# An attention kernel with relative positions: TensorE's loop written out, full-width corner products, jobs dealt by weight

## What was changed

TensorE's program for the seven middle groups is written out instead of looped; the other engines keep their loops. A corner is now loaded three times, one below the other (96 partitions), turned by one VectorE transpose per chunk, and split by GpSimd into three bf16 parts; the product takes a constant bf16 matrix `pick` (96 by 128) as weights and the parts as 32 moving columns, and writes all 128 rows of the bank. `plan` deals jobs out by weight rather than by count.

```diff
-        side = sb("side", [P, 2, HG * TPC, HP], F32)
+        side = sb("side", [HP * PARTS, 2, HG * TPC, HP], F32)
+        corner = sb("corner", [HP * PARTS, 2, HG * TPC, HP], F32)
+        cparts = sb("cparts", [HP * PARTS, 2, 2, HG * TPC, HP], BF16)
+        pick = sb("pick", [HP * PARTS, 2, P], BF16)
...
-        def plan(counts, *runs):
-
-
+        def weight(job):
+
+            if job[0] == "m":
+                return 7 if row_pieces(job[2], job[4])[1] is None else 11
+            return {"d": 2, "w": 11, "t": 17, "r": 6}[job[0]]
+
+        def plan(*runs):
 
             jobs = [(o, at + i, job) for o, at, js in runs for i, job in enumerate(js)]
-            steps = []
-            for i in range(QT):
-                k = counts[min(i, len(counts) - 1)]
-                if 1 < len(jobs) <= k and jobs[-1][2][0] == "r":
-                    k = len(jobs) - 1
-                steps.append([jobs.pop(0) for _ in range(min(k, len(jobs)))])
-            assert not jobs, jobs
+            total, done = sum(weight(j[2]) for j in jobs), 0
+            steps = [[] for _ in range(QT)]
+            for one in jobs:
+                steps[min(done * QT // total, QT - 1)].append(one)
+                done += weight(one[2])
             return steps
 
-        PLAN_B = plan([4, 4, 5, 5, 6], (0, AT_B + K1, JB[K1:]), (0, AT_C, JC[:EARLY]))
-        PLAN_B0 = plan([6], (0, AT_B + len(JWT), JB0), (0, AT_C, JC[:EARLY]))
-        PLAN_C1 = plan([4, 5, 5], (0, AT_C + EARLY, JC[EARLY:LATE]))
-        PLAN_C2 = plan([5], (0, AT_C + LATE, JC[LATE:]), (1, AT_A, JA[:AHEAD]))
-        PLAN_C2_END = plan([5], (0, AT_C + LATE, JC[LATE:]))
-        PLAN_A = plan([4] * 8 + [5], (1, AT_A + AHEAD, JA[AHEAD:]), (1, AT_B, JB[:K1]))
+        PLAN_B = plan((0, AT_B + K1, JB[K1:]), (0, AT_C, JC[:EARLY]))
+        PLAN_B0 = plan((0, AT_B + len(JWT), JB0), (0, AT_C, JC[:EARLY]))
+        PLAN_C1 = plan((0, AT_C + EARLY, JC[EARLY:LATE]))
+        PLAN_C2 = plan((0, AT_C + LATE, JC[LATE:]), (1, AT_A, JA[:AHEAD]))
+        PLAN_C2_END = plan((0, AT_C + LATE, JC[LATE:]))
+        PLAN_A = plan((1, AT_A + AHEAD, JA[AHEAD:]), (1, AT_B, JB[:K1]))
...
+                if last or qc:
+                    hold(s_corner, val(go, QC, qc))
+                for j in range(PARTS):
+                    sp.dma_start(side[HP * j:HP * j + HP, 0, :, :],
+                                 bass.AP(edge.tensor, edge.offset, [[SIDE, HP], [P * SIDE, HG * TPC], [1, HP]])).then_inc(s_side, 16)
+                    sp.dma_start(side[HP * j:HP * j + HP, 1, :, :],
+                                 bass.AP(skew.tensor, o + (P - HP) * PITCH + P, [[PITCH, HP], [SPAN, HG * TPC], [1, HP]])
+                                 ).then_inc(s_side, 16)
...
-                for h in (2 * pair, 2 * pair + 1):
-                    for qt, rows, place, pick in ((kt + 1, P - HP, 0, 0), (kt - 1, 0, P - HP, P - HP)):
-                        if TPC * qc <= qt < TPC * (qc + 1):
-                            place += P * qt - CH * qc
-                            mm = pe.matmul(st[rows:rows + HP, h, place:place + HP], side[:, qc % 2, TPC * h + qt - TPC * qc, :],
-                                           ident[:, pick:pick + HP], start=False, stop=True, skip_group_check=True,
-                                           tile_position=(0, rows))
+                for edge, qt in enumerate((kt + 1, kt - 1)):
+                    if TPC * qc <= qt < TPC * (qc + 1):
+                        place = P * qt - CH * qc + edge * (P - HP)
+                        for h in (2 * pair, 2 * pair + 1):
+                            mm = pe.matmul(st[:, h, place:place + HP], pick[:, edge, :],
+                                           cparts[:, qc % 2, edge, TPC * h + qt - TPC * qc, :],
+                                           start=False, stop=True, skip_group_check=True)
...
-            with pe.Fori(0, B * NG - 1) as g:
+            for g in range(B * NG - 1):
...
+            for j in range(PARTS):
+                for edge, place in ((0, P - HP), (1, 0)):
+                    rows = slice(HP * j, HP * j + HP)
+                    pool.tensor_copy(pick[rows, edge, place:place + HP], t["identb"][rows, rows]).then_inc(s_pick, 1)
...
+            def split_corners(go, qc):
+
+                done = [val(go, 4 * QC, 4 * qc + i + 1) for i in range(4)]
+                parts = cparts[:, qc % 2, :, :, :]
+                pool.wait_ge(s_corner, val(go, QC, qc + 1))
                 pool.sem_inc(s_seen, 1)
-            pool.sem_inc(s_pw, 1)
+                pool.tensor_copy(parts, corner[:, :, :, :]).then_inc(s_split, 1)
+                pool.wait_ge(s_split, done[0])
+                pool.sem_inc(s_seen, 1)
+                pool.tensor_tensor(corner[0:2 * HP, :, :, :], corner[0:2 * HP, :, :, :], parts[0:2 * HP], ALU.subtract
+                                   ).then_inc(s_split, 1)
+                pool.wait_ge(s_split, done[1])
+                pool.sem_inc(s_seen, 1)
+                pool.tensor_copy(parts[0:2 * HP], corner[0:2 * HP, :, :, :]).then_inc(s_split, 1)
+                pool.wait_ge(s_split, done[2])
+                pool.sem_inc(s_seen, 1)
+                rows = slice(HP, 2 * HP)
+                pool.tensor_tensor(parts[rows], corner[rows, :, :, :], parts[rows], ALU.subtract).then_inc(s_split, 1)
+                pool.wait_ge(s_split, done[3])
...
+            def chunk(go, qc, following):
                 take_off(go, qc)
                 for i in range(QT):
                     if QT * qc + i in BAND:
                         band(go, QT * qc + i)
+                    if i == 11 and following:
+                        split_corners(*following)
...
+            def turn_corners(go, qc):
+
+                dve.wait_ge(s_side, val(go, SIDES * QC, SIDES * (qc + 1)))
+                wait(dve, s_split, val(go, 4 * QC, 4 * qc))
+                dve.transpose(corner[:, :, :, :].rearrange("p e x q -> p (e x q)"),
+                              side[:, :, :, :].rearrange("p e x k -> p (e x k)")).then_inc(s_corner, 1)
...
                     if job == NEXT[qc]:
+                        turn_corners(go, qc)
```

More of the change, by code:

```diff
@@ L480, in attention @@
         s_near = [sem(f"near_loaded{i}") for i in range(2)]
-        s_side = [sem(f"side_loaded{i}") for i in range(2)]
+        s_side, s_corner, s_split, s_pick = sem("side_loaded"), sem("corner_turned"), sem("corner_split"), sem("pick_ready")
+        SIDES = 16 * 2 * PARTS
         s_wrote = [sem(f"rows_written{i}") for i in range(2)]
@@ L763, in run_job @@
                     ahead = go
-                    if job == r0[0] and not isinstance(go[0], int):
+                    if job == r0[0] and sum(go) < B * NG - 1:
                         loaded, ahead = s_q, (go[0], go[1] + 1)
@@ L819, in second @@
                     pe.wait_ge(s_row, val(go, NROW * QC, NROW * (qc + 1)))
-                    pe.wait_ge(s_side[qc % 2], val(go, 16 * QC, 32 * (qc // 2 + 1)))
+                    pe.wait_ge(s_split, val(go, 4 * QC, 4 * (qc + 1)))
                 own = TPC * qc <= kt < TPC * (qc + 1)
@@ L866, in chunk @@
                     prev = lambda: values(*((go, n - 1) if n else ((go[0], go[1] - 1), STEPS - 1)))
-                    if n == 0 and isinstance(go[0], int):
+                    if n == 0 and sum(go) == 0:
                         prev = lambda: None
@@ L888, in _ @@
                 run_job((0, 0), job, NR0 + i)
-            pe.wait_ge(s_ones, 7)
+            pe.wait_ge(s_ones, 5)
+            pe.wait_ge(s_pick, 1 + 2 * PARTS)
             chunk((0, 0), 0, PLAN_B0)
-            with pe.Fori(0, B * NG - 1) as g:
+            for g in range(B * NG - 1):
                 chunk((g, 0), 1, PLAN_C1)
@@ L963, in _ @@
                     pool.sem_inc(s_seen, 1)
-            for i, first in enumerate((HP, 2 * HP)):
-                pool.memset(side[first:first + HP, :, :, :], 0.0).then_inc(s_ones, 1)
-                pool.wait_ge(s_ones, 6 + i)
-                pool.sem_inc(s_seen, 1)
-            pool.sem_inc(s_pw, 1)
+            pool.memset(pick[:, :, :], 0.0).then_inc(s_pick, 1)
+            pool.wait_ge(s_pick, 1)
+            pool.sem_inc(s_seen, 1)
[3 more added lines that the diff above has]
+                    pool.tensor_copy(pick[rows, edge, place:place + HP], t["identb"][rows, rows]).then_inc(s_pick, 1)
+                    pool.wait_ge(s_pick, 2 * j + edge + 2)
+                    pool.sem_inc(s_seen, 1)
+            pool.sem_inc(s_pw, 1)
+            def split_corners(go, qc):
+                done = [val(go, 4 * QC, 4 * qc + i + 1) for i in range(4)]
+                parts = cparts[:, qc % 2, :, :, :]
+                pool.wait_ge(s_corner, val(go, QC, qc + 1))
+                pool.sem_inc(s_seen, 1)
+                pool.tensor_copy(parts, corner[:, :, :, :]).then_inc(s_split, 1)
[4 more added lines that the diff above has]
+                pool.wait_ge(s_split, done[1])
+                pool.sem_inc(s_seen, 1)
```

(25 more changed lines are left out.)

## The program it belongs to

```python
idx = jnp.clip(pos[None, :] - pos[:, None], -MAX_REL, MAX_REL) + MAX_REL   # MAX_REL = 20
rk2, rv2 = rel_k[idx], rel_v[idx]
attn1 = jnp.einsum('bhqd,bhkd->bhqk', q, k)
attn2 = jnp.einsum('bhqd,qkd->bhqk', q, rk2)
attn = jax.nn.softmax((attn1 + attn2) / scale, axis=-1)
w1 = jnp.einsum('bhqk,bhkd->bhqd', attn, v)
w2 = jnp.einsum('bhqk,qkd->bhqd', attn, rv2)
out = (w1 + w2).transpose(0, 2, 1, 3).reshape(B, S, E) @ Wo.T + bo
```

## The kernel as it stood

| | |
|---|---|
| median of three runs | 2776.26 us (2772.62 to 2783.86) |
| the profiled execution | 2780.79 us, span 2778.7 us |
| TensorE busy over the span | 2477.2 us (89%) |
| VectorE, ScalarE, GpSimd busy | 1797.3 (65%), 1319.8 (47%), 486.4 us (18%) |
| attention, from 775 to 1050 us: TensorE, VectorE, ScalarE, GpSimd | 257.19, 216.14, 153.36, 50.18 us of 275 |
| granted clock of TensorE in that stretch | 0.99 |
| corner products (L837): matmul records, slots | 1920, 352 |
| GpSimd's subtraction of the maxima (L975), 128x2048 | 3607 ns each, 32 times |

### Profiler output for the unedited kernel

The page is one execution under the profiler, slowest core; times in us unless marked ns, Lnnn a source line. Parts: engine busy times, 40 slices in busy tenths (PEclk is TensorE's granted clock), DMA queues, the critical chain, the costliest instruction groups (busy, mean ns, idle before and its releaser), DMA issues. The chain is left out here.

```text
span 2778.7 us, 55011 instructions
## 1 busy us (share of the span) xinstructions
PE 2477.2 (89%) x17240; PEld 1152.2 (41%) x17240; DVE 1797.3 (65%) x4873; ACT 1319.8 (47%) x1541; POOL 486.4 (18%) x892
## 2 busy tenths in 40 slices
PE   4838999999999999999999999899999669989998
PEld 2412333433433343343334334333433346656666
DVE  3848887877777777777877777887786142432123
ACT  2512655455456545555654555565456422342222
POOL 1550211111122112111211121112122120001000
PEclk8966999999999999999999999999999879999999
DMA  4883223333422342442233234333321240001000
GB/s 159 273 235 88 59 63 79 79 79 85 85 64 66 77 81 52 99 91 68 65 81 78 53 69 106 78 69 76 82 51 44 50 132 16 8 23 61 8 8 16
DMA packets 391606, 212.23 MB, mean 76 GB/s; under 512 B 179319, under 2 KB 380539, under 8 KB 391291
## 3 DMA queue, kind: packets, MB, share of 16 engines
q1 hardware_dynamic: 299930, 167.31, 25.4%
q10 hardware_dynamic: 91360, 41.05, 5.6%
HBM read 124.83 MB, written 83.02 MB: 75 GB/s over the span
## 5 line engine op out<-in xcount | busy, mean ns | idle before, releaser
L1034 DVE TENSOR_REDUCE mx<-sc_ps 128x1 f32<-128x512 f32 (+5 forms) x2368 | 1260.1, 570 | 397.1 <-PE sc_ps L810 380.9
L937 ACT ACTIVATE pr<-st_ps 128x1024 f32<-128x1024 f32 x1024 | 1003.7, 1022 | 801.8 <-PE st_ps L830 453.6
L810 PE MATMUL sc_ps<-ks,qs 96*128 96x512 bf16 (+3 forms) x2432 | 718.8, 361 | 58.7 <-DVE on L1069 17.1
L830 PE MATMUL st_ps<-qs,ks 99*128 99x512 bf16 (+3 forms) x2304 | 621.3, 350 | 26.4 <-issue 18.2
L856 PE MATMUL o_ps<-pr,vs 128*32 128x512 f32 (+4 forms) x5120 | 557.5, 525 | 0.4 <-ACT pr L937 0.4
L986 POOL COPY pw<-pr 32x128 f32<-32x128 f32 (+3 forms) x752 | 230.0, 306 | 1259.4 <-ACT pr L937 1163.9
L810 PEld LDWEIGHTS sc_ps<-ks,qs 96*128 96x128 bf16 x2432 | 195.6, 98 | 571.9 <-DVE mx L1034 222.3
L830 PEld LDWEIGHTS st_ps<-qs,ks 99*128 99x128 bf16 x2304 | 215.4, 100 | 222.3 <-ACT pr L937 69.4
L1423 PE MATMUL hp_ps<-x1t,w1s 128*128 128x512 f32 x512 | 231.0, 604 | 21.6 <-ACT hid L1499 17.5
L1499 ACT ACTIVATE hid<-hp_ps,b1s 128x512 f32<-128x512 f32 x128 | 86.1, 686 | 273.9 <-PE hp_ps L1423 273.7
L1437 PE MATMUL op_ps<-w2s,hid 128*128 128x256 f32 x960 | 212.7, 383 | 0.0
(11 more groups left out here) (148 smaller groups left out, 1363.3 us busy)
## 6 DMA issues: line engine op xcount, KB each, us to landing
near<-skewed_rows SPq DMA_DIRECT2D x32, 1280.0 KB, 7.5
skewed_rows<-band_rows ACTq DMA_DIRECT2D x98, 220.5 KB, 2.8
skewed_rows<-band_rows ACTq DMA_DIRECT2D x117, 147.0 KB, 2.1
k_parts<-parts SPq DMA_DIRECT2D x64, 192.0 KB, 3.4
qs<-q_parts SPq DMA_DIRECT2D x192, 64.0 KB, 2.4
ks<-k_parts SPq DMA_DIRECT2D x144, 64.0 KB, 2.3
ks<-k_parts SPq DMA_DIRECT2D x48, 192.0 KB, 6.6
v_ones<-vst SPq DMA_DIRECT2D x64, 136.0 KB, 2.2
```

Of the source, the lines that this page charges most:

```text
L810: mm = pe.matmul(bank[:, a - lo:e - lo], qs[0:KR, qc, h, q0:q0 + P], ks[0:KR, kind, h, a:e], start=(i == 0), stop=True, skip_group_check=True)
L830: mm = pe.matmul(st[:, h, a - CH * qc:e - CH * qc], ks[:, kind, h, P * kt:P * kt + P], qs[:, qc, h, a - CH * qc:e - CH * qc], start=(i == ...
L937: act.activation(pr[:, n % PRB, 2 * pair:2 * pair + 2, :], st[:, 2 * pair:2 * pair + 2, :], ACT.Exp).then_inc(s_exp, 1)
L1034: ins = dve.tensor_reduce(mx[:, row, place:place + 1], bank[:, a:e], AX.X, ALU.max)
```

## Measured

Change in run time: +2.6%.

The changed kernel took 2849.38 us (median of four runs, 2841.59 to 2853.75) against 2774.44 us: ratio 1.0263, 95% interval 1.0226 to 1.03. It is slower by some 75 us. The profiled execution took 2847.15 us, its span 2845.1 us.

A forecast was written before the change was run, and what follows sets the result against it. TensorE was taken to pace attention, its gains per group coming off the end eight times over. Loop 12 + corner slots 30 + even plan 25 - transposes 10 = 57 us, so 2776 becomes about 2718 us, range 2660 to 2765.

The forecast's parts named there:

- GpSimd's splits: Corner splits on GpSimd, four operations of 1 to 2 us per chunk: claimed off the path, GpSimd being 18% busy.
- the ring of four exponentiated steps: Buffering in attention: a ring of four steps was claimed to cover GpSimd's splits, so no cost was charged.
- The even plan: TensorE's 17.1, 16.9 and 8.8 us waits before score jobs: 25 us counted as gain; 44.9 us for maxima stays.
- The written-out loop: TensorE's loop turn: 18.2 us of issue-only waits over seven turns, 12 us counted since other engines keep loops.
- Corner slots: TensorE's 352 two-product corner slots: 0.25 us each to about 0.12 in bf16, worth about 30 us.
- The transposes: 32 added VectorE transposes of 1024 columns, 1.4 us each, 45 us in all; charged 10 us.
- the extra loads: The added corner loads: claimed to be early, with no cost charged in the sum.
- The strongest way to the other side: 960 corner products' weight loads don't overlap, transposes and splits stall scores and exponentials: about 2800 us; slower 0.08.
- a window of 275 us for a group: Attention stage: TensorE taken as busy 255 to 258 us of each 275 us group, VectorE 207 to 216.

## Looking back

### Why the prediction was wrong

The forecast was 2718 us, a gain of 57 (2776 less 57 is 2719); the kernel became 75 us slower. The main cause is GpSimd's split of the corners: with three of its four operations left out, the changed kernel took 2779.11 us against 2778.47 before, and the loss was gone. The second cause is the even plan, which costs 49 us there; the gains of the loop and the corners were smaller than the two together. What became of the prediction's steps:

- **GpSimd's splits were put off the path, at no cost.** This is the step that failed most. The argument was that GpSimd is 18% busy and that the ring of four exponentiated steps covers its delay. The delay was not the matter: no wait of TensorE is for something GpSimd wrote, and ScalarE's waits for GpSimd's copies out of the ring fell from 80.4 to 54.1 us. But four GpSimd operations of 1.03 to 2.12 us run at the end of a chunk, just when VectorE splits the row maxima into three bf16 parts, a chain that TensorE waits for. VectorE's casts beside them last until GpSimd's operation ends. Their mean lengths went from 175 and 174 to 676 and 1113 ns, and TensorE's wait for the maxima from 44.9 to 82.0 us. Leaving out the three operations is worth about 74 us with the even plan; with the old plan it is worth 63 us (2804.03 with the full split, 2739.24 with one cast, each against its own runs of before).
- **The even plan, forecast to gain 25 us, costs.** With the old plan in the changed kernel the time was 2804.03 us, so the plan costs 49 us there; 38 us where the split is one cast; 82 us on the written-out loop with the old corners. Old counts ran out of jobs about a step before a chunk's end. That free step hid VectorE's loop turn and gave keys time to land; dealt evenly, TensorE waits there for both, 34.1 and 22.7 us, against 10.9 and 1.9 us with the old plan. The idle time that the forecast wanted to share out was in use.
- **The written-out loop, counted at 12 us, gained 18**: 2757.95 against 2776.22 us by itself. TensorE's waits with nothing but issue behind them, 18.2 us before, fell by 14.7 us; the last 3.5 us are one wait ahead of the loop, which the forecast had taken for a turn.
- **Corner slots, counted at 30 us.** The mechanism was right and its size too small: a two-product slot fell by 0.20 us instead of 0.13. With the loop written out, new corners with only the first cast of the split brought TensorE's busy time from 2469.8 to 2396.9 us, but the time down only by 19 us.
- **The transposes, charged at 10 us, and the extra loads, called early, cost more.** In the same pair of runs TensorE's wait for VectorE's maxima over the windows went from 6.3 to 32.6 us. About 19 of the 32.6 us are 16 waits right behind a transpose; the longest, 7.1 us, is at the first chunk, where VectorE's transpose itself waits for the corners' load. So part of what the corners gave TensorE went into waiting for VectorE; where the rest went was not taken apart.
- **The strongest way to the other side** (weight loads that don't overlap, every transpose and split a full stall of scores and exponentials, 2800 us) had the sign right but mostly the wrong mechanism: a slot of 0.05 us for two products leaves no room for weight loads that don't overlap, and the split does its harm through VectorE's casts.

The forecast also took a window of 275 us for a group; groups lie some 246 us apart (TensorE's turns before at 1053.42, 1299.83 and 1545.69 us). Nothing in its sum hung on that.

The sum along one path, each difference taken against the runs of before: loop -18, new corners with one cast -19, rest of the split +63, even plan +49, together +75. Part of each cost is the clock: with the old plan the rest of the split made the same 16280 products of TensorE take 2414.8 us instead of 2396.9, and the even plan on top of it 2440.3 us, at granted clocks of 0.96, 0.98 and 0.94 over 300 to 2100 us. Around the wait of 4.16 us the changed kernel shows it (start and end, length; busy time of TensorE, its weight loads, VectorE, ScalarE, GpSimd; granted clock; DMA share; GB/s):

```profile
1184.00:1190.00 6.00, 4.75 (x33) 1.57 (x25) 4.94 (x23) 4.56 (x6) 4.25 (x4) 1.00 0.00 0
1190.00:1196.00 6.00, 3.09 (x13) 0.66 (x14) 3.70 (x6) 0.23 (x1) 5.40 (x3) 0.60 0.01 3
```

The second row holds most of the wait and the work behind it; its mean of 0.60 mixes the levels of 2.4 and 1.2 GHz. Taken by single microseconds, TensorE stands idle from 1189 to past 1192, and the clock is 1.00 until 1191 and 0.50 from 1192 to 1198. Over 300 to 2100 us the clock was 0.98 in the kernel before and 0.95 in the changed kernel with the split cut to one cast.

Left open: why the even plan costs 82 us with the old corners but 38 to 49 with the new ones. One difference is on record: with the new corners the even plan also shortens TensorE's wait for VectorE's window maxima by 8 to 9 us, with the old ones by 3.5. Whether moving the split away from the maxima would keep the gain wasn't tried.

### What to carry to other kernels

Low busy time does not make an engine free to use: ask which engine's operations will run beside it, and whether that engine is in a chain that the slowest engine waits for at that moment. Before filling idle steps, look at what ends just behind them (a loop's turn, a load, a chain of reductions); such slack may be spent already. And when several edits go in together, run each alone: here writing the loop out gained 18 us by itself, and the costs of the other two edits hid it.

### What the runs showed of the hardware

In this case a VectorE cast from SBUF to SBUF, 0.17 us long alone, was held by a GpSimd cast or subtraction that had started first, until its end: 39 casts of 39 in the changed kernel, 0.30 to 2.06 us long. One chunk's end:

```profile
1072.38 2.12 POOL L1002 TENSOR_TENSOR cparts<-corner,cparts 32x1024 bf16<-32x1024 f32 x1 [0.18 <-POOL cparts L998]
1072.55 0.25 DVE L1125 TENSOR_REDUCE mneg<-mx 128x16 f32<-128x96 f32 x1
1072.84 1.70 DVE L1126 CAST mparts<-mneg 128x16 bf16<-128x16 f32 x1
```

The reduction beside the same GpSimd operation takes its usual 0.25 us; the cast ends at 1074.54, GpSimd's operation at 1074.50. The Trainium skill, "SBUF — State Buffer", section "Who interferes with whom", says that casts on VectorE can take a pair of ports shared with GpSimd, that whichever issues first holds the pair for its whole instruction, and that a reduction never contends on this chip. This case's trace agrees: 1.70 us for the cast, 0.25 us for the reduction.

At a turn of its loop in the changed kernel VectorE stood idle for 5.25 us with score products waiting for it. TensorE, when it still had a loop, stood for 2.1 to 2.7 us at each of six turns, and for 5.2 to 6.4 us with the loop put back under the even plan; why longer there is open. VectorE's timeline in the changed kernel at one turn, then TensorE's:

```profile
1337.42 1.29 DVE L1082 TENSOR_REDUCE mx<-sc_ps 128x1 f32<-128x512 f32 x2 [0.25 <-PE sc_ps L819]
1343.96 0.69 DVE L1082 TENSOR_REDUCE mx<-sc_ps 128x1 f32<-128x512 f32 x1 [5.25 <-issue]
```

```profile
1339.84 0.38 PE L819 MATMUL sc_ps<-ks,qs 96*128 96x512 bf16 x1
1344.71 1.51 PE L819 MATMUL sc_ps<-ks,qs 96*128 96x512 bf16 x3 [4.50 <-DVEq L1070]
```

Before, the same turn fell into a stretch without jobs: VectorE was idle there for 8.00 us, and the 2.45 us of TensorE's own turn lay inside it.

Corner products in float32 on a narrow tile occupied a slot of 0.24 to 0.25 us whether it held two products or four; full-width bf16 products with 128 weight columns take 0.05 us for two and 0.10 for four. The idle time of the weight loads before them fell from 95.9 us, all of it issue, to 39.6 us, of which 6.6 were issue.
